# The input also arrives with its features first, and the linear bias is added by GpSimd instead of by a matmul

## The chip, the cores and the metric

The kernel runs on one core of one Trainium2 chip. The metric is the time of one execution on the device, in microseconds (us); lower is better. TensorE (PE), VectorE (DVE), ScalarE (ACT), GpSimd (POOL) and SyncE (SP, which issues all transfers here) run side by side, each through its own instructions in order, and meet at semaphores.

## What is computed

One post-norm transformer layer over `x` of 16 batches x 1024 tokens x 256 features, all float32: causal attention with 16 heads of 16 features, then a quantised linear layer, each with its residual and a layer norm.

```
W' = sigma_param / sigma(W, u) * W                  # spectral norm, sigma from W and u
q, k, v = split(x @ W_qkv', 3);  a = softmax(causal(q k^T / 4)) v;  a = a @ W_proj'
x1 = layernorm(x + a)
x_q = fp8_e4m3(clip(x1 / input_scale, -448, 448)) * input_scale
out = layernorm(x1 + x_q @ (weight * weight_scale)^T + bias)
```

## The kernel before

The layer is cut into batches; a batch has two halves of 512 tokens (`HALF`), and a half four tiles of 128 (`HT`). Three kinds of work are done on a batch, and at any time they concern different batches:

- **Projection** (events `p_...`): a half of x is loaded with tokens on partitions (`p_x`). TensorE transposes it, four transposes to each of the two feature blocks (`p_xt`, line 911), ScalarE copies the PSUM bank to `p_xt` in SBUF (`p_xt_copy`, line 991). Eight `p_qk` items (line 920) make q and k; each result is split into three bf16 parts: `p_hi` by ScalarE (998), `p_left` by VectorE (1102), `p_mid` by ScalarE (1002), `p_lo` by GpSimd (1199). Four `p_v` items (925) make v. The half is stored to scratch memory (lines 801, 806). `p_parts` and `p_v` have one buffer, so the first `p_hi` of a half waits until the stores of the half before have landed.
- **Attention** by groups of four heads, four groups to a batch. A group has 12 steps of four `scores` matmuls (855), each followed by an Exp of ScalarE (981); GpSimd masks the probabilities on the diagonal (`affine_select`, 1171); `values` matmuls (874) come two steps behind and wait for Exp and mask. The row maxima of the next group are found with matmuls (887) and VectorE reductions (1064, 1069) in between. The stacks of q and k of a group come back from scratch memory in 12 transfers (605), two groups ahead.
- **Finish** (events `f_...`) of a half: transpose of the attention output (932), projection (940), residual and norm, `f_x1` by ScalarE (1018) to `x1`, then scale (1023), clip, and, magic by VectorE (1131, 1135, 1139), push and pull by GpSimd (1217, 1221), which round to fp8. Then `f_qt` transposes (948), and per tile a `f_ff` job: a matmul of a matrix of ones with the three bf16 parts of the bias (956) and six with the weights (959); `f_add2` by VectorE (1116) adds `x1`; norm, `f_result` (1035) and the store.

All engines walk the same list of events, written by Python before the program is built. `group_events` writes the attention; `full_script`, `project_script` and `finish_script` write the other work as slots, in which `beside` hangs the chains without TensorE work; `weave` spreads the slots evenly over the attention. So with fewer slots, each is further from the next. In segments: the projection of batch 0 alone; the first maxima and group 0 with the projection of batch 1; then 15 rounds of four groups, the first with a projection alone, thirteen with both projection and finish (`full_script`), the last with a finish alone; then three groups with a finish, and the last finish alone. The woven work of a round has one PSUM bank (`X_BANK`), the maxima three.

SyncE takes its place in the same order. A load of x for the projection is issued where its event stands, that is behind the transfers of stacks that the event `begin` issues:

```python
if e.kind == "p_load":
    wait_past(sp, p_hi_ready, 2 * NG * 2 * b)
    load_x(2 * b, b, 0)
```

## Time and profile before

| | us |
|---|---|
| median of 3 runs (lowest, highest) | 2677.41 (2670.54, 2678.93) |
| the profiled execution, its own time | 2669.64 |
| its span, first to last instruction | 2667.9 |
| PE busy in the span | 2490.2 (93%) |
| VectorE busy | 2042.1 (77%) |
| ScalarE busy | 1889.9 (71%) |
| GpSimd busy | 908.5 (34%) |

The mean granted clock of TensorE is 0.977 of full speed. Busy time of an engine is the time in which it has an instruction in work; for TensorE the ends are modelled and neighbouring matmuls overlap. A row such as `x1024 | 272.0, 390 | 19.8 <-DVE p_left L1102` reads: so many instructions, their busy time in us, the mean of one in ns, the idle time ahead of them and who ended it.

### The profile page before, as it was taken

The page shows a single profiled execution, that of the slowest core. Times are in us where ns is not written, and L with a number is a line of the kernel's source. Part 1 is how long each engine was busy: PE and PEld are TensorE (multiplying, and loading weights), DVE is VectorE, ACT ScalarE, POOL GpSimd, SP SyncE. Part 2 cuts the span into 40 slices and gives each one's busy share as a digit, 9 for nine tenths or more (in the row PEclk, how much of TensorE's full clock was granted, in tenths as well). Part 3 has the DMA queues.
Part 4 walks back from the last instruction along what each step waited for, and adds up shares of the span by engine and source line. Part 5 has one row for each costly group of instructions (what it writes and reads, how often), then busy time and mean ns, then how long its engine had stood idle before and what let it go on. Part 6 is the DMA issues. An engine that isn't in the chain of part 4 may idle for free.

```text
span 2667.9 us, 51959 instructions
## 1 busy us (share of the span) xinstructions
PE 2490.2 (93%) x17044; PEld 1245.8 (47%) x17044; DVE 2042.1 (77%) x6827; ACT 1889.9 (71%) x4356; POOL 908.5 (34%) x1747
## 2 busy tenths in 40 slices
PE   4379999999999999999999999999999999999894
PEld 3234445445454544444454444445444544444333
DVE  2267788788887878888787888878788888889763
ACT  3156777777777777777777777777777777777673
POOL 1122233233433323343333334333333443324233
PEclk8799999999999999999999999999999999999997
DMA  2563664556556455655645565465556546554401
GB/s 75 102 116 79 112 128 68 132 104 113 107 104 139 71 131 102 117 107 104 136 75 131 98 125 103 101 136 79 131 95 135 96 98 136 80 122 66 94 17 60
DMA packets 266286, 275.26 MB, mean 103 GB/s; under 512 B 87329, under 2 KB 204194, under 8 KB 266018
## 3 DMA queue, kind: packets, MB, share of 16 engines
q1 hardware_dynamic: 266018, 271.93, 52.7%
q8 instruction: 138, 2.26, 0.4%
q14 instruction: 130, 1.06, 0.1%
HBM read 169.61 MB, written 100.66 MB: 101 GB/s over the span
## 4 chain that ended last, share of the span: by engine, by line
PE 71%; ACT 12%; DVE 9%; issue 3%; DMA 2%; SPq 1%; POOL 1%; ACTq 0%; DVEq 0%; POOLq 0%
PE a_pv L874 18%; PE a_s L855 17%; PE a_bank L887 14%; PE a_bank L920 6%; ACT a_probs L981 5%; DVE a_masked L1064 4%; PE a_bank L940 4%; PE a_bank L925 4%; PE a_bank L959 3%; ACT f_x L1018 2%; PE a_bank L903 2%; DVE p_left L1102 2%; PE a_bank L896 1%; ACT f_scaled L1023 1%; DMA p_x<-L_attn_batch 1%
## 5 line engine op out<-in xcount | busy, mean ns | idle before, releaser
L981 ACT ACTIVATE a_probs<-a_s 128x512 f32<-128x512 f32 (+3 forms) x3072 | 1405.7, 493 | 461.9 <-PE a_s L855 435.3
L1064 DVE CUSTOM_DVE_ANT_0 a_masked<-a_bank,w_causal 128x128 f32<-128x128 f32 (+3 forms) x2048 | 905.0, 485 | 160.9 <-PE a_bank L887 151.0
L855 PE MATMUL a_s<-a_q,a_k 99*128 99x512 bf16 (+3 forms) x3072 | 996.1, 330 | 10.3 <-ACT a_probs L981 5.6
L887 PE MATMUL a_bank<-a_k,a_q 96*128 96x512 bf16 (+3 forms) x3072 | 790.5, 327 | 36.8 <-DMA a_q<-scratch_qk 22.1
L1069 DVE TENSOR_REDUCE a_row_part<-a_bank 128x1 f32<-128x512 f32 x1024 | 666.8, 683 | 195.5 <-PE a_bank L887 192.6
L1171 POOL TENSOR_SCALAR_AFFINE_SELECT a_probs<-a_probs 128x512 f32<-128x512 f32 x512 | 327.6, 640 | 1077.1 <-ACT a_probs L981 1076.7
L874 PE MATMUL a_pv<-a_probs,a_v 128*32 128x512 f32 (+3 forms) x6144 | 655.6, 499 | 4.8 <-POOL a_probs L1171 3.5
L855 PEld LDWEIGHTS a_s<-a_q,a_k 99*128 99x128 bf16 x3072 | 290.6, 97 | 629.4 <-ACT a_probs L981 434.9
L887 PEld LDWEIGHTS a_bank<-a_k,a_q 96*128 96x128 bf16 x3072 | 290.9, 98 | 223.7 <-DVE a_row_max L1064 24.0
L920 PE MATMUL a_bank<-p_xt,w_qk 128*128 128x256 f32 x1024 | 272.0, 390 | 19.8 <-DVE p_left L1102 11.7
L1199 POOL TENSOR_TENSOR p_parts<-p_left,p_parts 128x256 bf16<-128x256 f32 x256 | 171.1, 670 | 320.2 <-ACT p_parts L1002 320.2
L874 PEld LDWEIGHTS a_pv<-a_probs,a_v 128*32 128x32 f32 x6144 | 121.3, 108 | 221.0 <-issue 154.0
L920 PEld LDWEIGHTS a_bank<-p_xt,w_qk 128*128 128x128 f32 x1024 | 183.7, 193 | 61.3 <-DVE p_left L1102 15.7
L1102 DVE TENSOR_TENSOR p_left<-a_bank,p_parts 128x256 f32<-128x256 f32 x256 | 107.8, 421 | 132.0 <-ACT p_parts L998 131.2
L1002 ACT ACTIVATE p_parts<-p_left 128x256 bf16<-128x256 f32 x256 | 106.6, 416 | 90.9 <-DVE p_left L1102 90.7
L998 ACT ACTIVATE p_parts<-a_bank 128x256 bf16<-128x256 f32 x256 | 98.5, 385 | 74.6 <-PE a_bank L920 65.0
L940 PE MATMUL a_bank<-w_proj,f_ot 128*128 128x256 f32 x512 | 136.0, 391 | 6.0 <-ACT f_ot L1013 6.0
L925 PE MATMUL a_bank<-w_v,p_xt 128*128 128x256 f32 x512 | 132.8, 383 | 1.5 <-DVE p_left L1102 1.3
L940 PEld LDWEIGHTS a_bank<-w_proj,f_ot 128*128 128x128 f32 x512 | 96.4, 196 | 30.3 <-issue 6.5
L959 PE MATMUL a_bank<-w_ffn,f_xqt 128*128 128x256 bf16 x768 | 108.3, 279 | 0.0
L1121 DVE BATCH_NORM_STATS2 f_stats<-f_y 128x6 f32<-128x256 f32 x256 | 106.4, 418 | 0.0
L925 PEld LDWEIGHTS a_bank<-w_v,p_xt 128*128 128x128 f32 x512 | 91.8, 190 | 19.0 <-DVE p_left L1102 2.8
(101 smaller groups left out, 1957.8 us busy)
## 6 DMA issues: line engine op xcount, KB each, us to landing
scratch_qk<-p_parts SPq DMA_DIRECT2D x96, 512.0 KB, 4.4
a_k<-scratch_qk SPq DMA_DIRECT2D x384, 128.0 KB, 6.2
a_q<-scratch_qk SPq DMA_DIRECT2D x384, 128.0 KB, 6.8
p_x<-L_attn_batch SPq DMA_DIRECT2D x32, 512.0 KB, 4.0
scratch_v<-p_v SPq DMA_DIRECT2D x32, 512.0 KB, 3.5
a_vin<-scratch_v SPq DMA_DIRECT2D x64, 256.0 KB, 9.6
scratch_out<-a_out_n SPq DMA_DIRECT2D x128, 128.0 KB, 3.0
f_x<-L_attn_batch SPq DMA_DIRECT2D x32, 512.0 KB, 4.2
```

Of the source, the lines that this page charges most:

```text
L855: nc.tensor.matmul(s_ps[(HG * s + h) % S_BANKS][:, 0:cols], k_stack[buf][0:STACK, h, kt * P:(kt + 1) * P], q_stack[buf][0:STACK, h, first: ...
L874: last = nc.tensor.matmul(pv_ps[32 * h:32 * h + 32, at:at + cols], v_ones[u % 2][:, kt, h, :], probs[s % PROBS][:, h, 0:cols], start=kt == ...
L887: last = nc.tensor.matmul(into[:, i * n:(i + 1) * n], q_stack[buf][0:ROWS, h0 + i, qt * P:(qt + 1) * P], k_stack[buf][0:ROWS, h0 + i, k0:k ...
L920: last = nc.tensor.matmul(into[:, 0:COLS], W["qk"][:, c, g, :], p_x_t[:, c, cols], start=c == 0, stop=c == KC - 1)
L925: last = nc.tensor.matmul(into[:, 0:D], p_x_t[:, c, x * P:(x + 1) * P], W["v"][:, c, :], start=c == 0, stop=c == KC - 1)
L940: last = nc.tensor.matmul(into[:, 0:D], f_o_t[:, c, x * P:(x + 1) * P], W["proj"][:, c, :], start=c == 0, stop=c == KC - 1)
L959: last = nc.tensor.matmul(into[:, 0:D], x_qt[:, c, x * P:(x + 1) * P], W["ffn"][:, part, c, :], start=False, stop=(c, part) == (KC - 1, 2))
L981: nc.scalar.activation(probs[s % PROBS][:, h, 0:cols], s_ps[(HG * s + h) % S_BANKS][:, 0:cols], ACT.Exp, scale=SCALE).then_inc(exp_done, 1)
L1064: last = nc.vector.tensor_tensor_reduce(out=masked[job.bank][:, i * cols:(i + 1) * cols], in0=from_bank[:, i * cols:(i + 1) * cols], in1=W ...
L1069: last = nc.vector.tensor_reduce(to, from_bank[:, 0:heads * cols].rearrange("p (h k) -> p h k", h=heads), AX.X, ALU.max)
L1171: nc.gpsimd.affine_select(out=block_, in_=block_, compare_op=ALU.is_ge, fill=0.0, base=0, pattern=[[0, HG], [1, P]], channel_multiplier=-1 ...
L1199: nc.gpsimd.tensor_tensor(part[:, 2], p_left[x % 2][:], part[:, 1], ALU.subtract).then_inc(p_lo_ready, 1)
```

## The change

The host hands the kernel `x` a second time, as `batch_transposed` of 16 x 256 x 1024. The projection loads its halves from there, features on partitions, straight into `p_xt`, which now has a buffer for each half; `p_xt` transposes and `p_xt_copy` are gone. The load of a half of batch b+1 is an event behind the last `p_v` of the same half of batch b; the two of batch 0 are issued ahead of everything. The bias is broadcast to all partitions once, the ones matmul is gone from `f_ff`, and two new GpSimd events `f_bias`, 128x512 each, add the bias in place to `x1` behind the second pull; the first `f_add2` of a half also waits for them. The scripts are respaced: a projection has 12 slots in place of 14, a full round 46 in place of 50, and in `full_script` the eight `p_qk` slots of half 0 stand where two transposes and eight stood.

```diff
--- before.py
+++ after.py
...
@@ -123,13 +118,7 @@
                 sp.dma_start(u_proj[:], A["u_proj"].partition_broadcast(P)).then_inc(loaded, 16)
                 for i, name in enumerate(("sigma_qkv", "sigma_proj", "input_scale", "weight_scale")):
                     sp.dma_start(scal[:, i:i + 1], A[name].partition_broadcast(P)).then_inc(loaded, 16)
-                sp.dma_start(bias_row[:], A["bias"].partition_broadcast(1)).then_inc(loaded, 16)
-
-                sp.wait_ge(parts_ready, 1)
-                sp.wait_ge(consts, 4)
-                for i in range(3):
-                    sp.dma_start(W["bias3"][i:i + 1, :], bias_parts[0:1, i, :]).then_inc(bias_placed, 16)
-                sp.wait_ge(bias_placed, 48)
+                sp.dma_start(W["bias"][:], A["bias"].partition_broadcast(P)).then_inc(loaded, 16)
 
             @block.gpsimd
             def _(pool):
@@ -417,13 +400,8 @@
 
 
     slots = []
-    for c in range(KC):
-        pe = Event("p_xt", ahead, c, h, 0.55, fills)
-        slots.append([pe, Event("p_xt_copy", ahead, c, h, needs=pe)])
-    xt_last = pe
-    slots[1].append(Event("p_load_next", ahead, 0, h, needs=pe))
     for i in range(NG * 2):
-        pe = Event("p_qk", ahead, i, h, 0.95, fills, needs=xt_last)
+        pe = Event("p_qk", ahead, i, h, 0.95, fills)
         slots.append([pe, Event("p_hi", ahead, i, h, needs=pe), Event("p_left", ahead, i, h, needs=pe),
                       Event("p_mid", ahead, i, h, needs=pe), Event("p_lo", ahead, i, h)])
     slots[-1].append(Event("p_store_qk", ahead, 0, h))
@@ -431,6 +409,7 @@
         pe = Event("p_v", ahead, t, h, 0.95, fills)
         slots.append([pe, Event("p_v_copy", ahead, t, h, needs=pe)])
     slots[-1].append(Event("p_store_v", ahead, 0, h, needs=pe))
+    slots[-1].append(Event("p_load", ahead + 1, 0, h, needs=pe))
     return slots
 
 
@@ -464,7 +443,7 @@
         [ev("f_clip", 0), ev("f_clip", 1)],
         [ev("f_and", 0), ev("f_and", 1)],
         [ev("f_magic", 0), ev("f_push", 0), ev("f_magic", 1)],
-        [ev("f_pull", 0), ev("f_push", 1), ev("f_pull", 1)],
+        [ev("f_pull", 0), ev("f_push", 1), ev("f_pull", 1), ev("f_bias", 0), ev("f_bias", 1)],
         [],
     ]
     pe = Event("f_qt", ahead, 0, h, 0.75, fills)
@@ -489,10 +468,9 @@
 
 def beside(slots, *chains):
 
-    for i, slot in enumerate(slots):
-        for chain, at in chains:
-            if 0 <= i - at < len(chain):
-                slot += chain[i - at]
+    for chain, at in chains:
+        for i, events in enumerate(chain):
+            slots[min(at + i, len(slots) - 1)] += events
     return slots
 
 
@@ -502,12 +480,11 @@
     p0, p1 = (project_items(p_ahead, h, fills) for h in range(2))
     front0, middle0, back0, after0 = finish_items(f_ahead, 0, fills)
     front1, middle1, back1, after1 = finish_items(f_ahead, 1, fills)
-    slots = front0 + p0[:10] + front1[:2] + back0 + front1[2:] + p0[10:] + p1[:8] + back1 + p1[8:]
-    mid0_at, mid1_at = len(front0), len(front0) + 10 + 2 + len(back0) + 4
-    after0_at = len(front0) + 10 + 2 + len(back0)
+    slots = front0 + p0[:8] + front1[:2] + back0 + front1[2:] + p0[8:] + p1[:8] + back1 + p1[8:]
+    mid0_at, mid1_at = len(front0), len(front0) + 8 + 2 + len(back0) + 4
+    after0_at = len(front0) + 8 + 2 + len(back0)
     after1_at = mid1_at + 12 + len(back1)
     beside(slots, (middle0, mid0_at), (after0, after0_at), (middle1, mid1_at), (after1, after1_at))
-    slots[0].insert(1, Event("p_load", p_ahead, 0, 0))
     slots[len(slots) - 7].append(Event("f_load", f_ahead + 1, 0, 0, needs=front1[-1][0]))
     return slots
 
@@ -740,9 +716,9 @@
                         sp.wait_ge(v_spread, NG * it + u - 1)
                     load_v(sp, S, T, it + u // NG, u % NG)
 
-                def load_x(n, b, h):
-                    rows = A["x"][bass.ds(b * N + h * HALF, HALF), :]
-                    sp.dma_start(p_x[:], rows.rearrange("(t p) d -> p t d", p=P)).then_inc(p_loaded, 16)
+                def load_x_t(b, h):
+                    src = A["x_t"][bass.ds(b, 1), :, h * HALF:(h + 1) * HALF]
+                    sp.dma_start(p_x_t[h][:], src.rearrange("a (c p) n -> p (a c) n", p=P)).then_inc(p_loaded[h], 16)
 
                 def load_finish_x(b, h):
                     rows = A["x"][bass.ds(b * N + (1 - h) * HALF, HALF), :]
@@ -784,14 +760,10 @@
                         dst = S["out"][bass.ds(it + u // NG, 1), x, :, :, g * GD:(g + 1) * GD]
                         sp.dma_start(dst.rearrange("a p t n -> (a p) t n"),
                                      out_n[x][:].rearrange("p t h d -> p t (h d)")).then_inc(out_stored[x], 16)
-                    if e.kind == "p_load":
-
-                        wait_past(sp, p_hi_ready, 2 * NG * 2 * b)
-                        load_x(2 * b, b, 0)
-                    if e.kind == "p_load_next" and h == 0:
+                    if e.kind == "p_load" and b < nb:
 
                         sp.wait_ge(full, made.number + 1)
-                        load_x(2 * b + 1, b, 1)
+                        load_x_t(b, h)
                     if e.kind == "p_store_qk":
 
                         sp.wait_ge(p_lo_ready, 2 * NG * (half_number(e, it) + 1))
@@ -825,6 +797,8 @@
                         dst = A["result"][bass.ds(b * N + (1 - h) * HALF, HALF), :]
                         sp.dma_start(dst.rearrange("(t p) d -> p t d", p=P), y2[:]).then_inc(stored, 16)
 
+                for h in range(2):
+                    load_x_t(0, h)
                 run(handle)
                 for c in range(2):
                     sp.wait_ge(out_stored[c], 16 * NG * nb + 16)
@@ -904,25 +878,17 @@
                                                        W["ident"][:])
                         last.then_inc(full, 1)
 
-                    if e.kind == "p_xt":
-                        if x == 0:
-                            pe.wait_ge(p_loaded, 16 * (half_number(e, it) + 1))
-                        for t in range(HT):
-                            last = nc.tensor.transpose(into[:, t * P:(t + 1) * P], p_x[:, t, x * P:(x + 1) * P],
-                                                       W["ident"][:])
-                        last.then_inc(full, 1)
                     if e.kind == "p_qk":
                         if x == 0:
-
-                            pe.wait_ge(free[made.bank], made.after)
+                            pe.wait_ge(p_loaded[h], 16 * (it + u + 1))
                         g, cols = x // 2, slice(x % 2 * COLS, x % 2 * COLS + COLS)
                         for c in range(KC):
-                            last = nc.tensor.matmul(into[:, 0:COLS], W["qk"][:, c, g, :], p_x_t[:, c, cols],
+                            last = nc.tensor.matmul(into[:, 0:COLS], W["qk"][:, c, g, :], p_x_t[h][:, c, cols],
                                                     start=c == 0, stop=c == KC - 1)
                         last.then_inc(full, 1)
                     if e.kind == "p_v":
                         for c in range(KC):
-                            last = nc.tensor.matmul(into[:, 0:D], p_x_t[:, c, x * P:(x + 1) * P], W["v"][:, c, :],
+                            last = nc.tensor.matmul(into[:, 0:D], p_x_t[h][:, c, x * P:(x + 1) * P], W["v"][:, c, :],
                                                     start=c == 0, stop=c == KC - 1)
                         last.then_inc(full, 1)
                     if e.kind == "f_ot":
@@ -953,11 +919,10 @@
                         if x == 0:
 
                             pe.wait_ge(free[made.bank], made.after)
-                        nc.tensor.matmul(into[:, 0:D], W["ones_b"][:], W["bias3"][:], start=True, stop=False)
                         for c in range(KC):
                             for part in range(3):
                                 last = nc.tensor.matmul(into[:, 0:D], x_qt[:, c, x * P:(x + 1) * P],
-                                                        W["ffn"][:, part, c, :], start=False,
+                                                        W["ffn"][:, part, c, :], start=(c, part) == (0, 0),
                                                         stop=(c, part) == (KC - 1, 2))
                         last.then_inc(full, 1)
 
@@ -986,10 +951,6 @@
 
                             act.wait_ge(inv_ready, 2 * group + 1 - x)
                         nc.scalar.activation(out_t[x][:], pv_ps[:], ACT.Copy).then_inc(evacuated, 1)
-                    if e.kind == "p_xt_copy":
-                        act.wait_ge(full, made.number + 1)
-                        nc.scalar.activation(p_x_t[:, x, :], bank[made.bank][:], ACT.Copy
-                                             ).then_inc(free[made.bank], 1)
                     if e.kind == "p_hi":
                         if x == 0:
 
@@ -1112,6 +1073,7 @@
                     if e.kind == "f_add2":
                         if x == 0:
                             dve.wait_ge(stored, 16 * n + 16)
+                            dve.wait_ge(x1_biased, 2 * n + 2)
                         dve.wait_ge(full, made.number + 1)
                         nc.vector.tensor_tensor(y2[:, x, :], bank[made.bank][:, 0:D], x1[h][:, x, :], ALU.add
                                                 ).then_inc(free[made.bank], 1)
@@ -1212,6 +1174,12 @@
                         nc.gpsimd.tensor_tensor(offset[i][:], neg_mean[i][:], rstd[i][:], ALU.mult
                                                 ).then_inc(offset_ready[i], 1)
                     piece = slice(2 * x, 2 * x + 2)
+                    if e.kind == "f_bias":
+
+                        pool.wait_ge(scaled_ready, 2 * n + x + 1)
+                        nc.gpsimd.tensor_tensor(x1[h][:, piece, :], x1[h][:, piece, :],
+                                                W["bias"][:].unsqueeze(1).to_broadcast([P, 2, D]), ALU.add
+                                                ).then_inc(x1_biased, 1)
                     if e.kind == "f_push":
                         pool.wait_ge(magic_ready, 2 * n + x + 1)
                         nc.gpsimd.tensor_tensor(scaled[:, piece, :], scaled[:, piece, :], magic[:, piece, :], ALU.add
@@ -1286,6 +1254,10 @@
         a = np.ascontiguousarray(inputs[name])
         arrays[name] = a
         args.append(nc.dram_tensor(name, a.shape, mybir.dt.from_np(a.dtype), kind="ExternalInput").ap())
+        if name == "L0_attn_batch":
+            t = np.ascontiguousarray(a.transpose(0, 2, 1))
+            arrays["batch_transposed"] = t
+            args.append(nc.dram_tensor("batch_transposed", t.shape, mybir.dt.from_np(t.dtype), kind="ExternalInput").ap())
     args.append(nc.dram_tensor("result", [NB, N, D], FP32, kind="ExternalOutput").ap())
     layer_program(nc, *args)
     r = run_bass_kernel_spmd(nc, [arrays], core_ids=[0])
...
```

On SyncE, ahead of and behind the first transfers of stacks: `p_x` and `p_xt` are x for the projection, `a_k`, `a_q` and `a_vin` are stacks and v of a group. Before:

```order
L605 DMA a_k<-scratch_qk 16x4x1024
L605 DMA a_q<-scratch_qk 16x4x1024
L611 DMA a_vin<-scratch_v 128x512
L745 DMA p_x<-L_attn_batch 128x4x256 x2
L801 DMA scratch_qk<-p_parts 128x4x512 x3
```

and now:

```order
L721 DMA p_xt<-batch_transposed 128x2x512
L773 DMA scratch_qk<-p_parts 128x4x512 x3
L778 DMA scratch_v<-p_v 128x4x256
L721 DMA p_xt<-batch_transposed 128x2x512
L581 DMA a_k<-scratch_qk 16x4x1024
L581 DMA a_q<-scratch_qk 16x4x1024
```

The loads of batch 1 stood behind the stacks of groups 0 and 1 and now stand ahead of both.

On ScalarE, where half 1 of the projection of batch 1 meets the first Exp (`a_probs`). Before:

```order
L1009 ACTIVATE p_v<-a_bank 128x4x64 x4
L991 ACTIVATE p_xt<-a_bank 128x512
L981 ACTIVATE a_probs<-a_s 128x512
L991 ACTIVATE p_xt<-a_bank 128x512
L981 ACTIVATE a_probs<-a_s 128x512 x7
L998 ACTIVATE p_parts<-a_bank 128x256
```

and now:

```order
L970 ACTIVATE p_v<-a_bank 128x4x64 x4
L959 ACTIVATE p_parts<-a_bank 128x256
L963 ACTIVATE p_parts<-p_left 128x256
L946 ACTIVATE a_probs<-a_s 128x512 x2
L959 ACTIVATE p_parts<-a_bank 128x256
L946 ACTIVATE a_probs<-a_s 128x512 x3
```

The first `p_hi` of the half (`p_parts<-a_bank`), which waits for the stores of half 0, stood behind eight Exps and two copies, and now follows the last copy of v at once.

On GpSimd, the rounding of half 0 in a full round (`f_scaled` is a push, `f_xq` a pull, `AFFINE_SELECT` the mask). Before:

```order
L1217 TENSOR_TENSOR f_scaled<-f_scaled,f_magic 128x512
L1199 TENSOR_TENSOR p_parts<-p_left,p_parts 128x256
L1221 TENSOR_TENSOR f_xq<-f_scaled,f_magic 128x512
L1217 TENSOR_TENSOR f_scaled<-f_scaled,f_magic 128x512
L1221 TENSOR_TENSOR f_xq<-f_scaled,f_magic 128x512
L1171 AFFINE_SELECT a_probs<-a_probs 128x4x128
```

and now:

```order
L1185 TENSOR_TENSOR f_scaled<-f_scaled,f_magic 128x512
L1189 TENSOR_TENSOR f_xq<-f_scaled,f_magic 128x512
L1185 TENSOR_TENSOR f_scaled<-f_scaled,f_magic 128x512
L1189 TENSOR_TENSOR f_xq<-f_scaled,f_magic 128x512
L1180 TENSOR_TENSOR f_x<-f_x,w_bias 128x512 x2
L1133 AFFINE_SELECT a_probs<-a_probs 128x4x128
```

The two additions of the bias stand between the last pull and the mask. Against the attention the first push has moved back by three `scores` matmuls (from behind the 58th of the round to behind the 61st), and `f_qt` on TensorE has moved forward by two (from behind the 70th to behind the 68th).

## Rows read from the trace of the kernel before

**Rows 1.** Stretches: length, busy us of PE, PEld, DVE, ACT, POOL, then PEclk, DMA share, GB/s

```profile
1072.00:1227.00 155.00, 153.09 (x1068) 76.85 (x1065) 126.72 (x425) 117.37 (x274) 56.66 (x109) 1.00 0.57 110
95.44:110.71 15.27, 0.59 (x1) 0.11 (x2) 0.69 (x1) 0.00 (x0) 0.61 (x1) 0.50 1.01 146
```

**Rows 2.** Chain that ended last: the same item, eight full rounds apart

```profile
1072.21 1.06 PE a_bank L920 x4
...
2312.54 1.06 PE a_bank L920 x4
```

**Rows 3.** Timeline of TensorE: start, us, line, operation, in brackets the wait ahead

```profile
212.13 0.60 PE L911 MATMUL a_bank<-w_ident,p_x 128*128 128x128 f32 x4
212.57 0.38 PE L855 MATMUL a_s<-a_q,a_k 99*128 99x512 bf16 x1
...
1087.77 0.27 PE L956 MATMUL a_bank<-w_bias,w_ones_b 128*128 128x256 bf16 x1
1087.88 0.81 PE L959 MATMUL a_bank<-w_ffn,f_xqt 128*128 128x256 bf16 x6
```

**Rows 4.** Timeline of TensorE, the two long stalls of the start

```profile
110.71 1.09 PE L911 MATMUL a_bank<-w_ident,p_x 128*128 128x128 f32 x4 [14.68 <-DMA p_x<-L_attn_batch]
204.76 1.09 PE L911 MATMUL a_bank<-w_ident,p_x 128*128 128x128 f32 x4 [17.07 <-DMA p_x<-L_attn_batch]
```

**Rows 5.** Timeline of ScalarE, first half of batch 0

```profile
40.35 1.08 ACT L991 ACTIVATE p_xt<-a_bank 128x512 f32<-128x512 f32 x2
43.60 0.38 ACT L998 ACTIVATE p_parts<-a_bank 128x256 bf16<-128x256 f32 x1 [2.16 <-PE a_bank L920]
```

**Rows 6.** Transfers of line 806, and timelines of SyncE and TensorE at the first scores

```profile
DMA to landing us min/median/max: 3.0/3.5/6.9
...
145.96 0.42 SPq L806 DMA_DIRECT2D scratch_v<-p_v  x1
147.14 0.38 PE L855 MATMUL a_s<-a_q,a_k 99*128 99x512 bf16 x1 [1.19 <-DMA a_q<-a_shift_t]
```

**Rows 7.** Timelines of SyncE and ScalarE in a full round, at half 1

```profile
1058.24 0.37 SPq L806 DMA_DIRECT2D scratch_v<-p_v  x1
...
1060.79 0.60 ACT L991 ACTIVATE p_xt<-a_bank 128x512 f32<-128x512 f32 x1
```

**Rows 8.** Timelines of GpSimd and TensorE in a full round, at half 0

```profile
1165.75 1.38 POOL L1217 TENSOR_TENSOR f_scaled<-f_scaled,f_magic 128x512 f32<-128x512 f32 x1 [0.51 <-DVE f_magic L1139]
...
1171.06 1.28 POOL L1221 TENSOR_TENSOR f_xq<-f_scaled,f_magic 128x512 bf16<-128x512 f32 x1
1173.59 0.64 POOL L1171 TENSOR_SCALAR_AFFINE_SELECT a_probs<-a_probs 128x512 f32<-128x512 f32 x1 [1.25 <-ACT a_probs L981]
...
1174.06 0.62 PE L948 MATMUL a_bank<-w_ident_b,f_xq 128*128 128x128 bf16 x8
...
1177.90 1.06 PE L874 MATMUL a_pv<-a_probs,a_v 128*32 128x512 f32 x8
```

**Rows 9.** Instructions on `f_magic`: duration ns min/median/max

```profile
L1139 DVE TENSOR_SCALAR f_magic<-f_magic x64: 403/420/1029, 389.9 to 2644.8; 128x512 f32<-128x512 f32 x64
L1217 POOL TENSOR_TENSOR f_scaled<-f_scaled,f_magic x64: 1259/1278/1393, 390.3 to 2647.7; 128x512 f32<-128x512 f32 x64
```

**Rows 10.** Timelines of GpSimd, ScalarE and VectorE in the last finish

```profile
2638.11 0.20 POOL L1212 TENSOR_TENSOR f_offset<-f_neg_mean,f_rstd 128x4 f32<-128x4 f32 x1
2638.39 2.06 ACT L1018 ACTIVATE f_x<-f_y,f_offset,f_rstd 128x256 f32<-128x256 f32 x4
2640.35 1.32 ACT L1023 ACTIVATE f_scaled<-f_x,w_inv_input_scale 128x512 f32<-128x512 f32 x2
2642.50 0.74 DVE L1131 TENSOR_SCALAR f_scaled<-f_scaled 128x512 f32<-128x512 f32 x2
...
2651.75 0.20 POOL L1212 TENSOR_TENSOR f_offset<-f_neg_mean,f_rstd 128x4 f32<-128x4 f32 x1
2652.43 2.06 ACT L1035 ACTIVATE f_y<-f_y,f_offset,f_rstd 128x256 f32<-128x256 f32 x4
```

24 lines of the change are left out of this document (6 added, 18 removed).

## The prediction

> **What bounds the kernel now.** I read the stretches first, then the chain that ended last, then the waits at the start. In one full round TensorE is busy 153.09 of 155 us at the full granted clock, VectorE 126.72, ScalarE 117.37, GpSimd 56.66 [rows 1]. The chain passes the same projection item every round; between two of them eight rounds apart lie 1240.3 us, 155.04 us a round [rows 2]. So in the thirteen full rounds what TensorE no longer does is time won, as long as nothing new keeps it waiting. The start is different: TensorE stands still twice, 14.68 and 17.07 us, and both times what ends it is the load of x for the projection [rows 4]. In the first of them the transfers' share is 1.01 while the engines do almost nothing [rows 1]: that load stands in the queue behind the stacks of two groups, and TensorE meets the transpose that needs it long before the maxima run out.
>
> **The change, part by part.**
>
> *Transposes of x.* Four transposes take TensorE from 212.13 to 212.57, 0.44 us, although the row gives them 0.60, as the next matmul begins under their end [rows 3]. A round has four such sets: 1.76 us. Their four copies leave ScalarE, which has time to spare in a round.
>
> *Ones matmul.* It starts 0.11 us ahead of the six it stood before [rows 3]; its weight load lies under the matmul ahead. Eight in a round: 0.88 us. Together 2.64 us a round.
>
> *New waits in a round.* Three places.
> First, `f_qt` of half 0. It now stands two scores earlier and the rounding three later. Before, the pushes and pulls ran from 1165.75 to 1172.34 and `f_qt` began at 1174.06, 1.7 us later [rows 8]. In the new order one item less stands ahead of the first push on TensorE and no `p_lo` lies between push and pull; I lay the rows out anew from the 60th score and get the last pull at about 1172.5 and TensorE at `f_qt` at about 1172.3. The second magic can also meet a push: such a VectorE instruction took up to 1029 ns where 420 is usual [rows 9]. I take 0.5 us lost, with 0 and 1.5 as ends.
> Second, the first `p_hi` of half 1. It needs the store of v of half 0, issued at 1058.24, and such a store lands after 3.0 us at least, 3.5 in the middle [rows 6, 7]: 1061.2 to 1061.7. It takes the place of the copy at 1060.79, 0.3 us later as `p_qk` is longer than the transposes [rows 7]. ScalarE waits some 0.1 to 0.6 us there, with the Exps of the next scores and VectorE's maxima behind it. I take 0.3, ends 0 and 1.5.
> Third, 46 slots over the same attention move the VectorE work about. I take 0.2 us, ends 0 and 1.
> That leaves 2.64 - 1.0 = 1.64 us a round, 13 times: 21.3 us.
>
> *GpSimd's bias.* No such addition is in the trace; the nearest rows are the pushes, the same shape and kind, at 1278 ns [rows 9]. Four in a round are 5.1 us for an engine with 98 us free [rows 1]. Two stand ahead of a mask: from 1172.3 they end near 1174.9 and the mask near 1175.5, and its `values` come at 1177.90 [rows 8]; 2.4 us of cover, 2 if TensorE is earlier. `f_add2` comes behind a longer chain (transpose, copy, matmul). So nothing in the rounds.
>
> *Start.* Batch 0: the first split began at 43.60, and ScalarE was free of other work from 40.35 [rows 5]; the q and k results will wait for it there: 3.25 us won. Both stalls go, as the loads are issued ahead of the stacks: 14.7 and 17.1 us [rows 4]. The transposes in the first maxima and in round 0 are worth 1.0 (VectorE's maxima also fill that time) and 1.8, and matmuls behind the second stall that ran at the lower clock (1.09 us for four transposes against 0.60) another 0.5 [rows 3, 4]. But a wait takes the place of each. Behind the first, `p_hi` of half 1 now precedes the first Exp and waits for the store of v issued at 145.96, so to 149.5; a second `p_qk`, which needs that bank, then stands ahead of the first scores, so these start near 151.3 where they started at 147.14 [rows 6]: 4.2 us, of which the two `p_qk` done early (1.06 each, [rows 2]) give 2.1 back. 2 us lost, ends 0 and 6. Behind the second, the first half of round 0 meets the store of the half before: 1.5 us, ends 0 and 4. And the early loads of 512 KB share the transfers with the stores that everything waits for: 2 us, ends 0 and 4. The start gives 3.25 + 14.7 + 17.1 + 1.0 + 1.8 + 0.5 - 2 - 1.5 - 2 = 32.9 us.
>
> *End.* The last finish is a chain of latencies and GpSimd is in it. The bias of half 0 stands ahead of the norm of half 1: its offset came at 2638.3 and would come 2.56 us later. ScalarE starts on it at once, and its scale ended at 2641.67 where the clip began at 2642.50 [rows 10]: 0.8 us of cover, 1.7 lost. The bias of half 1 then stands ahead of the second norm of half 0, whose offset was there at 2651.95 and used at 2652.43 [rows 10]: 2.1 lost, as store, `f_add2` and the last norm hang on it. The two finishes before have the same order and more beside it: 1 us. Lost 4.8, ends 2 and 7. Ones matmuls in these three finishes: 1 us won.
>
> *Sum.* 21.3 + 32.9 - 4.8 + 1 = 50.4 us. The profiled execution took 2669.64 us, so 2619.3 on its scale. It lies 0.9 us under the lowest of the three runs, whose median is 2677.41; the mean of all four is 2674.1. From that: 2623.7, and I say 2624.
>
> **The rivals.**
>
> *The rounds give it back.* If the three new waits cost 2.6 us together, only start and end count: 2624 + 21 = 2645. For it: the two margins that I worked out are tenths of a us, and both waiting instructions have Exps or maxima behind them. Against it: there is slack of up to three scores buffers ahead of ScalarE.
>
> *The stall at the start only changes its name.* The transfers are saturated there [rows 1]. If the stores of q, k and v or the stacks land later by what the x loads took, 20 or so of the 32 us stay: 2624 + 22 = 2646. Against it: the new loads are short and are issued where the queue is waiting for stores.
>
> *Slower: the masks.* GpSimd works in order and now has 2.56 us of bias ahead of a mask twice a round. If it came late, `values` would wait in TensorE's queue and all behind them. The cover is about 2 us; to be slower by 8 us over all, each of thirteen rounds has to lose 4.5 us more than forecast, so GpSimd would be 6.5 us behind. Then 2682 and more. Its 98 idle us speak against it; only additions of twice the length of a push could do it.
>
> *Slower: VectorE held by GpSimd.* The row of `f_magic` with its 1029 ns says that some VectorE instructions are held beside a GpSimd one [rows 9]. If each of the four additions held VectorE for its length and TensorE's maxima banks ran out each time, that is 5.1 us a round, 66 in all: 2690. What stands beside the additions in the order are reductions and subtractions that read PSUM, and those show one length whatever GpSimd does, so I give it little. This is the rule of the Trainium skill, "SBUF — State Buffer", section "Who interferes with whom": VectorE and GpSimd share a port pair under an exclusive lock, taken by `tensor_scalar` in its two-port mode and by instructions with two SBUF inputs. By that rule, too, the PSUM readers are spared; the trace agrees with its length of 1029 ns for the one `tensor_scalar` that meets a push.
>
> **How the numbers follow.** The forecast has 0.63, the rounds that give back 0.18, the start 0.10, the masks 0.04, the held VectorE 0.05. With every new wait at nothing the forecast's sum is 13 x 1.0 + 5.5 + 2.8 larger: 21 us, 2603. With start and rounds at their worse ends it meets the two rivals, 2646, and 4 for both a little. Range 2602 to 2650, which leaves out the slow cases and part of the mixed ones. Within 0.3% is 8 us, about what a measurement of this kernel tells from no change; only a held VectorE at about half its price comes there. Faster 0.91, same 0.02, slower 0.07.
>
> **What the profile after would show.** A round of 153.4 us (152.4 with no new wait); no wait of 15 us on a load of x, and TensorE standing some 2 to 4 us ahead of the first scores; `f_qt` in half 0 waiting tenths of a us for the last pull, the first `p_hi` of half 1 for a transfer; additions at 1.28 us; two late norms in the last finish. I am wrong if a round stays at 155 or more, if the stores at the start land much later, or if the additions take far longer than the pushes.

## The result, and the profile after

| | before | after |
|---|---|---|
| median (lowest, highest) of 4 runs each, us | 2675.92 (2670.54, 2678.93) | 2614.14 (2609.78, 2618.22) |
| the profiled execution, us | 2669.64 | 2609.78 |

The ratio is 0.9771 (95% interval 0.9744 to 0.9799): 2.3% faster, 61.8 us between the medians. Forecast were 2624 us and a range of 2602 to 2650.

The page of the changed kernel, its first lines (span, and busy time, share and instructions of each engine):

```profile
span 2608.1 us, 51150 instructions
PE 2454.3 (94%) x16660; PEld 1207.0 (46%) x16660; DVE 2041.9 (78%) x6823; ACT 1855.4 (71%) x4292; POOL 983.9 (38%) x1810
```

TensorE lost 35.9 us of work, ScalarE 34.5, and GpSimd has 75.4 more; VectorE stayed. The span lost 59.8 us, more than TensorE's work, so about 24 us were time in which it stood still.

**Where the 59.9 us between the two profiled executions lie.** GpSimd copies v once for each of the 64 groups, in both kernels at the same place of the attention, so its starts are marks. The copy of group 5 ends the start; 52 groups (thirteen full rounds) on is that of group 57.

| stretch | before | after | difference | forecast |
|---|---|---|---|---|
| start, to the copy of group 5 | 324.81 | 293.10 | -31.7 | -32.9 |
| thirteen full rounds | 2012.27 | 1980.75 | -31.5 | -21.3 |
| from the copy of group 57 to the end of the span | 330.8 | 334.3 | +3.4 | +3.8 |

A second profile of the changed kernel (the first run below) has 296.57, 1980.57 and 338.35 us in the three stretches. So the rounds repeat within 0.2 us, but the start gained 28.2 there in place of 31.7, and the end lost 7.5 in place of 3.4. The split of one profile is good to some 4 us at both ends.

*A round.* The chain of the changed kernel, the same reduction ten rounds apart; then a round's stretch; then TensorE's longest waits in it (us in total, times, longest). They answer to [rows 1, 2]:

```profile
660.85 1.28 DVE a_row_part L1030 x2
...
2186.59 1.28 DVE a_row_part L1030 x2
```

```profile
1053.16:1205.65 152.49, 150.41 (x1045) 74.29 (x1046) 126.78 (x425) 115.01 (x269) 61.27 (x113) 1.00 0.58 112
```

```profile
PE a_s L829 <- ACT a_probs L946: 0.9, 3, 0.5
PE a_bank L914 <- POOL f_xq L1189: 0.3, 1, 0.3
```

1525.7 us by ten is 152.57 a round, where it was 155.04. In this round TensorE is busy 150.41 us, and of the three places that the forecast named only `f_qt`, 0.3 us, shows on it as a wait of its own. Ten rounds together, before and after (length, then busy us of TensorE first), say what was work and what was waiting:

```profile
786.62:2337.08 1550.46, 1530.73 (x10642) 768.06 (x10641) 1266.37 (x4241) 1172.93 (x2721) 565.66 (x1081) 1.00 0.57 110
748.21:2273.85 1525.64, 1504.52 (x10405) 743.08 (x10408) 1268.07 (x4241) 1150.27 (x2681) 612.66 (x1122) 1.00 0.57 112
```

A round lost 2.62 us of TensorE's work, and its idle time rose from 1.97 to 2.11, by 0.14.

*The start.* From the copy of group 1 to that of group 5, where the second stall of [rows 4] stood, it took 159.7 us and takes 142.0, in both profiles. Ahead of that, at the place of the first stall, the transfers and what waits for them:

```profile
126.80 0.42 SPq L778 DMA_DIRECT2D scratch_v<-p_v  x1
127.27 0.50 SPq L721 DMA_DIRECT2D p_xt<-batch_transposed  x1
...
130.36 0.38 ACT L959 ACTIVATE p_parts<-a_bank 128x256 bf16<-128x256 f32 x1 [5.69 <-DMA scratch_v<-p_v]
...
131.25 2.08 PE L886 MATMUL a_bank<-p_xt,w_qk 128*128 128x256 f32 x4 [4.75 <-DVE p_left L1063]
...
133.12 0.63 PE L829 MATMUL a_s<-a_q,a_k 99*128 99x512 bf16 x1
```

Apart from the very first load of batch 0, TensorE waits for no load of x any more. The wait that the forecast put in the place of the first is there: `p_hi` at 130.36 waits for the store of v issued at 126.80, and TensorE, two items later, for `p_left`, 4.75 us. The first scores start at 133.12 where they started at 147.14 [rows 6].

*GpSimd, half 0 of a full round*; it answers to [rows 8], with TensorE's `values` behind the mask:

```profile
1126.84 1.27 POOL L1189 TENSOR_TENSOR f_xq<-f_scaled,f_magic 128x512 bf16<-128x512 f32 x1
1128.06 2.51 POOL L1180 TENSOR_TENSOR f_x<-f_x,w_bias 128x512 f32<-128x512 f32 x2
...
1128.25 0.61 PE L914 MATMUL a_bank<-w_ident_b,f_xq 128*128 128x128 bf16 x8 [0.35 <-POOL f_xq L1189]
...
1130.53 0.63 POOL L1133 TENSOR_SCALAR_AFFINE_SELECT a_probs<-a_probs 128x512 f32<-128x512 f32 x1
...
1132.62 1.07 PE L848 MATMUL a_pv<-a_probs,a_v 128*32 128x512 f32 x8
```

An addition takes 1.27 us, as a push does. The mask ends at 1131.16, 1.46 us ahead of its `values`: cover, but less than the 2 to 2.4 that I took.

*The end*, ScalarE at the two late norms; it answers to [rows 10]:

```profile
2577.64 2.07 ACT L979 ACTIVATE f_x<-f_y,f_offset,f_rstd 128x256 f32<-128x256 f32 x4 [2.28 <-POOL f_offset L1174]
...
2592.58 2.07 ACT L996 ACTIVATE f_y<-f_y,f_offset,f_rstd 128x256 f32<-128x256 f32 x4 [1.88 <-POOL f_offset L1174]
```

### The profile page after: what moved, and what is told of

The parts are those of the page before. It is cut to its first block, busy times and chain, and to the rows that moved or that the text cites. A ratio compares the mean times of both kernels' runs of the same rounds, so it can differ in the third digit from the quotient of the medians.

```text
span 2608.1 us, 51150 instructions
## 1 busy us (share of the span) xinstructions
PE 2454.3 (94%) x16660; PEld 1207.0 (46%) x16660; DVE 2041.9 (78%) x6823; ACT 1855.4 (71%) x4292; POOL 983.9 (38%) x1810
## 4 chain that ended last, share of the span: by engine, by line
PE 66%; DVE 14%; ACT 7%; POOL 5%; issue 3%; DMA 2%; SPq 0%; ACTq 0%; DVEq 0%; POOLq 0%
PE a_pv L848 16%; PE a_s L829 16%; PE a_bank L861 13%; PE a_bank L886 6%; DVE a_masked L1025 5%; PE a_bank L906 4%; PE a_bank L891 4%; ACT a_probs L946 3%; PE a_bank L924 3%; DVE p_left L1063 2%; DVE a_row_part L1030 2%; POOL f_xq L1189 2%; PE a_bank L877 2%; POOL f_scaled L1185 2%; PE a_bank L870 1%
```

## The experiments

Each is given with its ratio to the kernel before in the same batch of runs. There were four batches, whose medians of before were 2673.05, 2671.96, 2675.20 and 2673.69 us. The changed kernel was run again in the first alone; elsewhere it is compared by its ratio there. "A round" is the mean of ten by the copies of v (155.05 before, 152.57 after).

**The changed kernel again**, no edit.

> The changed kernel once more, on the same chip as the three others, so that they can be set against it: 61 us faster than before, ratio 0.977, a round of 152.5 us.

2613.3 us, ratio 0.9773 (0.9759 to 0.9786); a round 152.55. From the copy of group 63 to the end it takes 115.8 us, where the first profile has 114.7.

**Half of the change: features first, the bias still by TensorE.** The changed kernel with `ev("f_bias", ...)` taken out and the ones matmul put back.

```diff
-        [ev("f_pull", 0), ev("f_push", 1), ev("f_pull", 1), ev("f_bias", 0), ev("f_bias", 1)],
+        [ev("f_pull", 0), ev("f_push", 1), ev("f_pull", 1)],
...
+                        nc.tensor.matmul(into[:, 0:D], W["ones_b"][:], W["bias3"][:], start=True, stop=False)
```

> The changed kernel with the bias still added by the ones matmul (1x256 row in three bf16 parts), GpSimd without the additions: the part with the input that comes features first alone. My theory: start 32 us faster as in the changed kernel, 1.76 us a round less 0.2 us of new waits (13 rounds, 20 us), the end as before: about 53 us faster than before, 2623, a round of 153.4 to 153.5 us. Rival, that the rounds gain because of the bias part: a round above 154 us.

2618.6 us, ratio 0.9800 (0.9786 to 0.9815). A round is 153.32 us, so the features first give 1.73 a round, and the bias by GpSimd 0.75. From the copy of group 63 to the end it takes 111.7 us, as before (111.7), where the changed kernel has 114.7 and 115.8: the additions cost 3 to 4 us at the end. In the medians this half gives 54 us of the 60 of this batch, and the bias by GpSimd the other 5.

**The other half: additions alone.** The kernel before, its scripts and transposes kept, with `f_bias` behind the second pull and without the ones matmul.

```diff
-        [ev("f_pull", 0), ev("f_push", 1), ev("f_pull", 1)],
+        [ev("f_pull", 0), ev("f_push", 1), ev("f_pull", 1), ev("f_bias", 0), ev("f_bias", 1)],
...
-                        nc.tensor.matmul(into[:, 0:D], W["ones_b"][:], W["bias3"][:], start=True, stop=False)
```

> The kernel before with the bias part alone: no ones matmul, two additions of 128x512 on GpSimd per half, transposes of x kept. My theory: a full round loses eight starts of 0.11 us, 0.88 us, so 13 rounds and the finish beside the last group of rounds give 12 us; the last finish costs 4 to 5 us as the additions stand ahead of two norms there. Together 7 to 8 us faster, 2668 where before has 2676, a round of 154.2 us. Rival, masks: the two additions (2.56 us) stand ahead of a mask with 2.4 us of cover, so values waits and a round stays at 155 or grows, total equal or slower. Rival, held VectorE: VectorE rows beside the additions grow past their usual lengths, round over 155.

2709.7 us, ratio 1.0133 (1.0119 to 1.0147): 36.6 us slower than before, where I expected a gain. A round is 157.1 us, and the thirteen take 25 us more than before; 6 us more lie behind the copy of group 57. Another 6 lie ahead of the copy of group 5, at 331 us, and cannot be the additions' own, as the first of them starts at 403 us. The timelines at half 1, and then what `values` waited for the masks in the whole execution (us, times; it was 3.5, 2 before):

```profile
1096.01 2.48 POOL L1201 TENSOR_TENSOR f_x<-f_x,w_bias 128x512 f32<-128x512 f32 x2
...
1098.44 0.63 POOL L1155 TENSOR_SCALAR_AFFINE_SELECT a_probs<-a_probs 128x512 f32<-128x512 f32 x1
...
1099.22 0.42 PE L858 MATMUL a_pv<-a_probs,a_v 128*32 128x128 f32 x8 [2.21 <-POOL a_probs L1155]
```

```profile
  POOL a_probs L1155: 34.1, 16
```

In the order of before a mask stands right behind the last pull of half 1, and there it had almost no cover. Before:

```profile
1081.22 1.27 POOL L1221 TENSOR_TENSOR f_xq<-f_scaled,f_magic 128x512 bf16<-128x512 f32 x1
1082.45 0.63 POOL L1171 TENSOR_SCALAR_AFFINE_SELECT a_probs<-a_probs 128x512 f32<-128x512 f32 x1
...
1083.23 0.43 PE L874 MATMUL a_pv<-a_probs,a_v 128*32 128x128 f32 x8
```

It ended at 1083.08, 0.15 us ahead of its `values`; with 2.5 us of additions ahead it is late by 2.2. The changed kernel at the same place:

```profile
1187.21 1.46 POOL L1185 TENSOR_TENSOR f_scaled<-f_scaled,f_magic 128x512 f32<-128x512 f32 x1
1188.62 0.63 POOL L1133 TENSOR_SCALAR_AFFINE_SELECT a_probs<-a_probs 128x512 f32<-128x512 f32 x1
...
1194.69 2.50 POOL L1180 TENSOR_TENSOR f_x<-f_x,w_bias 128x512 f32<-128x512 f32 x2
1197.15 1.30 POOL L1161 TENSOR_TENSOR p_parts<-p_left,p_parts 128x256 bf16<-128x256 f32 x2
```

The respaced script puts this mask ahead of the last three operations of the rounding, and the additions of half 1 have no mask close behind. In its thirteen full rounds `values` waits for no mask at all. So it is the new order, which came with the respacing that I had priced as a loss of 0.2 us a round, that lets the additions run without a cost in the rounds.

**The additions behind the mask.** The previous kernel, the two additions one slot later (so also in the script of the last finish). On GpSimd only half 1 changes in a full round: they now follow the mask.

```diff
-        [ev("f_pull", 0), ev("f_push", 1), ev("f_pull", 1), ev("f_bias", 0), ev("f_bias", 1)],
-        [],
+        [ev("f_pull", 0), ev("f_push", 1), ev("f_pull", 1)],
+        [ev("f_bias", 0), ev("f_bias", 1)],
```

> The kernel before with the additions alone, as in the first experiment, which was 36.6 us slower than before (a round of 157.1 us against 155.05); but the two additions of each half stand one slot later in the scripts. On GpSimd that changes the order at one place of a full round, at half 1: there the additions now follow the mask of the last diagonal step and the four small operations on the row maxima, and stand between two p_lo; at half 0 they stand where they stood. Theory, the late mask: the whole loss of a round was the mask of half 1, which values waited for 2.2 us and which handed the delay on; with the mask ahead of the additions that wait is gone, a round takes 155.05 - 0.88 = 154.2 us, and 13 x 2.9 = 38 us come back: about 2672 us where before has 2673, ratio 0.995 to 1.003. Rival, the additions cost their time wherever they stand (they hold VectorE, or GpSimd is late for p_lo and for the stores of q and k): a round stays above 156.5 us, 2700 us and more, ratio 1.010 and above. In between, a round of about 155.5 us, would say that p_lo behind the additions is late as well.

2669.0 us, ratio 0.9985 (0.9976 to 0.9994); a round 154.29 us. `values` waits for no mask of a full round any more, where it waited 2.2 us in each of the thirteen. The theory of the late mask gave 154.2 and 2672; the rival, that the additions cost their time wherever they stand, is out. The additions moved by one slot are worth 40 us by the ratios, 35 of them in the full rounds. Even so the bias alone gains nothing over all: the rounds win 10 us, and in the profile the end is 7 us longer than before and the start 4.

**Twice and four times the additions**, in the changed kernel: copies that write a spare tile, ahead of the true ones.

```diff
+                        for i in range(3):
+                            wait_past(pool, spare_done, 3 * (2 * n + x) + i)
+                            nc.gpsimd.tensor_tensor(spare[:], x1[h][:, piece, :],
+                                                    W["bias"][:].unsqueeze(1).to_broadcast([P, 2, D]), ALU.add
+                                                    ).then_inc(spare_done, 1)
```

> The changed kernel with every addition of the bias preceded by one more of the same size into a spare tile, so 5.1 us instead of 2.56 ahead of the mask, 10.2 us more GpSimd time a round in both halves together counted as 5.1 more; the result is unchanged. Rival masks: the cover is 2 to 2.4 us, so at half 0 the mask comes about 2.6 us later than its cover and TensorE loses up to 2.6 us a round, 13 x 2.6 = 34 us, and some 5 us more at the end. My theory says the same in size, 1 to 2.6 us a round, as the cover is nearly used up by the additions as they are; if the round stays at 152.5, the cover is larger than I read.

> The same with three more additions of the same size ahead of each, 10.2 us ahead of the mask instead of 2.56, GpSimd busy 15 us more a round. If a late mask holds values one for one past the cover: 7.7 us more GpSimd time than now ahead of it, 6 to 8 us a round at half 0 and less at half 1, 80 to 120 us over all, slower than the kernel before. If GpSimd catches up without holding TensorE: within 10 us of the changed kernel.

Twice: 2636.8 us, ratio 0.9871 (0.9845 to 0.9896), a round 153.70, 1.13 more than the changed kernel. Four times: 2827.6 us, ratio 1.0584 (1.0558 to 1.0610), a round 165.5, 12.9 more; over all some 213 us above the changed kernel, where I expected 80 to 120. The waits of TensorE in a round, twice and then four times:

```profile
PE a_pv L850 <- POOL a_probs L1135: 1.1, 1, 1.1
```

```profile
PE a_pv L850 <- POOL a_probs L1135: 6.4, 1, 6.4
PE a_bank L863 <- DVE a_row_part L1032: 2.6, 2, 2.4
```

The cover read above says the same: 2.54 us more of additions less 1.46 is 1.1 late; 7.6 less 1.46 is 6.2, where 6.4 were measured. With the short wait the loss is the wait alone. With 6.4 us it is twice the wait: the maxima run into it, and in the ten microseconds around it the granted clock is 0.72 in the mean, part of them at 1.2 GHz in place of 2.4.

```profile
1199.04:1209.04 10.00, 3.58 (x19) 1.10 (x17) 2.40 (x5) 1.26 (x4) 8.41 (x9) 0.72 0.00 1
```

**The additions beside the clip.** The changed kernel, each addition ahead of a clip, which is a `tensor_scalar` of VectorE from SBUF to SBUF.

```diff
-        [ev("f_clip", 0), ev("f_clip", 1)],
+        [ev("f_bias", 0), ev("f_clip", 0), ev("f_bias", 1), ev("f_clip", 1)],
```

> The changed kernel with the additions moved ahead of the clips of the same half, beside VectorE's clip and and instructions, which are tensor_scalar with one SBUF input. If GpSimd holds VectorE for its length whatever VectorE does, the reductions beside it grow as well. If only such tensor_scalar instructions are held: the rows of clip and and grow from 0.42 to up to 1.3 us at their longest, reductions and subtractions keep their length, and the round changes by under 0.5 us. The end gains 4 us as the additions no longer stand ahead of the norms.

2667.6 us, ratio 0.9986 (0.9971 to 1.0000): all but nothing is left of the gain. A round is 157.06. I expected less than 0.5 us of change in it. First the clip in the changed kernel (ns min/median/max), then clip and reduction in this one, then its timelines:

```profile
L1093 DVE TENSOR_SCALAR f_scaled<-f_scaled x64: 404/423/766, 354.5 to 2581.0; 128x512 f32<-128x512 f32 x64
```

```profile
L1093 DVE TENSOR_SCALAR f_scaled<-f_scaled x64: 419/1353/1495, 362.7 to 2650.9; 128x512 f32<-128x512 f32 x64
...
L1030 DVE TENSOR_REDUCE a_row_part<-a_bank x1024: 657/681/694, 92.1 to 2565.5; 128x1 f32<-128x512 f32 x171
```

```profile
1147.39 2.67 POOL L1180 TENSOR_TENSOR f_x<-f_x,w_bias 128x512 f32<-128x512 f32 x2
...
1147.59 2.75 DVE L1093 TENSOR_SCALAR f_scaled<-f_scaled 128x512 f32<-128x512 f32 x2
...
1150.26 1.87 DVE L1030 TENSOR_REDUCE a_row_part<-a_bank 128x1 f32<-128x512 f32 x3
...
1151.00 0.65 PE L877 MATMUL a_bank<-w_ident,a_out_t 128*128 128x128 f32 x4 [2.20 <-DVE a_row_part L1030]
```

Two clips take 2.75 us where they take 0.8, about as long as the two additions (2.67) that began 0.2 us ahead; the reductions behind them come late, the maxima banks are full, and TensorE stands 2.20 us. In the stretch of ten microseconds with this stall and in the next the granted clock is 0.92 and 0.91 in the mean, part of the time at 1.2 GHz, and TensorE's busy time in a round is 1.8 us more than in the changed kernel, for the same matmuls. `values` waits for no mask in its full rounds either. That is the rival "VectorE held by GpSimd" with a price of its own, 4.5 us a round, close to its 5.1. The reductions, which read PSUM, keep their 0.68 us, as the forecast said. This is the rule of the Trainium skill, "SBUF — State Buffer", section "Who interferes with whom": whichever of the two comes first gets the shared ports for its whole instruction and the other blocks. The trace agrees, with 1353 ns for 423. The changed kernel escapes it, as its additions stand beside reductions and not beside a clip. The 4 us that I expected at the end did not come: from the copy of group 63 it takes 115.0 us.

**Late loads.** The changed kernel with its loads where those of x stood, behind the stacks.

```diff
-    slots[-1].append(Event("p_load", ahead + 1, 0, h, needs=pe))
+    slots[0].insert(1, Event("p_load", p_ahead, 0, 0))
...
+    if h == 0:
+        slots[1].append(Event("p_load", ahead, 0, 1))
```

> The changed kernel with the loads of the projection's input where they stood before, behind the transfers of stacks (half 0 at the head of the script, half 1 behind the second q and k item of half 0); everything else as changed. My theory: both stalls of the start come back (15 and 17 us) while the waits that took their place shrink by some 3 to 5 us, the rounds stay at 152.5: 26 to 30 us slower than the changed kernel, 2642. Rival, that the start gained because two transposes, their copies and cold matmuls are gone and the loads have longer rows: within 5 us of the changed kernel, 2614 to 2619.

2651.6 us, ratio 0.9918 (0.9904 to 0.9931): 38 us above the changed kernel in the same batch, a round 152.69, nearly the same. The two stalls are back:

```profile
105.71 2.04 PE L887 MATMUL a_bank<-p_xt,w_qk 128*128 128x256 f32 x4 [14.93 <-DMA p_xt<-batch_transposed]
...
146.33 2.08 PE L887 MATMUL a_bank<-p_xt,w_qk 128*128 128x256 f32 x4 [4.73 <-DVE p_left L1064]
...
202.97 2.05 PE L887 MATMUL a_bank<-p_xt,w_qk 128*128 128x256 f32 x4 [15.37 <-DMA p_xt<-batch_transposed]
```

So the earlier issue of the loads, not the missing transposes, is what the start gains: the copy of group 5 comes 34.7 and 31.2 us later than in the two profiles of the changed kernel, and 3.0 later than before. I had expected 2642; the wait on the store of v (4.73) stands here beside the stalls and may explain half of the difference; the rest I could not place.

**A semaphore of its own for the store of v.** `p_hi` then waits for the stores of q and k alone, and the copy of v for that of v.

```diff
-                                     p_v[:].rearrange("p g t d -> p g (t d)")).then_inc(p_stored, 16)
+                                     p_v[:].rearrange("p g t d -> p g (t d)")).then_inc(p_v_stored, 16)
```

> The changed kernel with a semaphore of its own for the store of v: the first p_hi of a half waits for the stores of q and k alone, p_v_copy for that of v. My theory: the wait ahead of the first scores, 4.75 us on TensorE, goes, so does a part of the wait for the stores between the halves of batch 0 (landing of v 6.3 us behind its issue, q and k are issued up to 2 us earlier), and the 0.6 us of ScalarE in each round: 5 to 8 us faster than the changed kernel, nearly all of it in the first 170 us. Rival, that the wait is covered by the maxima and the stacks: under 2 us.

2605.3 us, ratio 0.9757 (0.9743 to 0.9770). The 4.75 us are 1.31; from the copy of group 0 to the first scores it takes 36.4 us where the changed kernel took 39.4; a round is 152.49, 0.08 less. So this new wait costs 3 to 4 us at the start, where I expected 5 to 8, and next to nothing in the rounds, though ScalarE stands some 0.6 us for it in most of them. By the ratios it is 4 us, with intervals that still overlap.

**`f_qt` of half 0 one slot later.**

```diff
-    slots = front0 + p0[:8] + front1[:2] + back0 + front1[2:] + p0[8:] + p1[:8] + back1 + p1[8:]
+    slots = front0 + p0[:8] + front1[:3] + back0 + front1[3:] + p0[8:] + p1[:8] + back1 + p1[8:]
```

> The changed kernel with f_qt of half 0 and what follows it one slot (3.3 us) later in the thirteen full rounds. My theory in the prediction: f_qt waits 0.5 us for the last pull, so 0.5 us a round, 6 us in all, would come back. From the trace after the change the wait is 0.3 us, of which ScalarE's and VectorE's backlog may cover all: then under 2 us. Rival: the respaced VectorE work makes it slower.

2608.0 us, ratio 0.9762 (0.9745 to 0.9779), a round 151.94 us, 0.63 less than the changed kernel, for a wait of 0.3 that is gone; thirteen make 8 us. The ratio shows some 3 of them, and its interval reaches from none to nearly all. In the profiled execution the start is 6.3 us longer than in the first profile of the changed kernel: the stretch from the copy of group 0 to that of group 1 took 63.2 us at a granted clock of 0.77, where that one had 57.4 at 0.92. Whether that hides the rest in the other executions is not shown.

**The additions of the last finish behind the next norm**, and the same with the semaphore of its own.

```diff
-    rest[3] += middle1[0] + middle1[1]
+    rest[3] += middle1[0] + middle1[1] + middle0[9][3:]
...
-    back0[4] += middle1[9] + after0[0] + after0[1]
+    back0[4] += middle1[9][:3] + after0[0] + after0[1] + middle1[9][3:]
```

> The changed kernel with the two additions of a half behind the next norm in GpSimd's order, in the script of the finishes without a projection only (the last three). My theory: the 1.7 and 2.1 us that the additions cost in the last finish, and up to 1 us in the two before, come back: 4 to 5 us faster than the changed kernel, all of it behind 2400 us. Rival, that the end got longer for another reason (the granted clock, the transfers): no difference.

> Both edits together, the additions behind the next norm in the last three finishes and the store of v with its own semaphore. If they are independent, as I think, since one acts at the start and one at the end: 9 to 13 us faster than the changed kernel, 2602 to 2605 where the changed one has 2614.

2611.0 us, ratio 0.9773 (0.9759 to 0.9786), no gain where I expected 4 to 5 us; both together 2604.8 us, ratio 0.9747 (0.9734 to 0.9760), the fastest kernel here, and not to be told from the semaphore alone. I had expected 9 to 13 us of both, and got some 7. In the last finish the two late norms follow their pulls 2.4 and 2.0 us sooner, but the same lines serve a finish beside attention just ahead, and there the additions now stand in front of two masks:

```profile
2497.49 2.49 POOL L1180 TENSOR_TENSOR f_x<-f_x,w_bias 128x512 f32<-128x512 f32 x2
2499.93 1.22 POOL L1133 TENSOR_SCALAR_AFFINE_SELECT a_probs<-a_probs 128x512 f32<-128x512 f32 x2
...
2500.71 0.64 PE L848 MATMUL a_pv<-a_probs,a_v 128*32 128x256 f32 x8 [2.64 <-POOL a_probs L1133]
```

In this profile the mask eats what the norms win: from the copy of group 63 it takes 115.9 us. With the semaphore as well, the same wait of 2.65 us is there, and yet that stretch takes 111.6 us, where the semaphore alone has 115.0. So why the first showed no gain stays open in part.

## Why the prediction was right, and where it missed

- **What bounds the kernel**: right. TensorE in the rounds, two stalls on loads at the start; removed work came off a round almost one for one.
- **Removed work, 2.64 us a round**: right. TensorE is busy 2.62 us less. With the features first alone it is 1.79 less (1.76 forecast), and the ones matmul is the other 0.83 (0.88 forecast).
- **New waits in a round, 1.0 us**: the term that was mis-sized. TensorE's idle time grew by 0.14 us. `f_qt` 0.5 was 0.3 on TensorE, `p_hi` 0.3 was 0.08, and for the respacing, put at a loss of 0.2, these figures leave no loss, as 0.14 is less than the two together. With `f_qt` a slot later TensorE is idle 1.77 us in a round, less than the 1.97 before, and busy 150.17, 0.28 less than in the changed kernel, for a reason that I did not find. I had given each place a loss and none a gain. Over thirteen rounds this is 10 us, and the forecast was 9.5 too high between the profiled executions.
- **The start, 32.9 us**: 31.7 and 28.2 in the two profiles. The part with the second stall is steady: 17.7 won, and the forecast's terms there (17.1, 1.8 and 0.5 won, 1.5 lost) make 17.9. The first split of batch 0 starts at 41.00 us where it started at 43.60; the setup ended 0.65 us later, so the term of 3.25 is there in full. The part with the first stall, from the copy of group 0 to that of group 1, is not steady: the order of the changed kernel took 57.0, 57.1, 57.4, 59.2, 61.4, 61.7, 63.2 and 66.6 us in eight executions, at granted clocks of 0.92 in the first three and 0.68 in the last, where before took 68.6 at 0.86. That the start came out within 1.2 us of its forecast in the first profile is in part luck.
- **The end, 4.8 lost, 1 won**: 3.4 and 7.5 lost in the two profiles. Both late norms are there, 2.28 and 1.88 us of waiting, and 3.0 of the 3.4 lie behind the copy of group 63, where they are. In the second profile 4.0 lie there, and 3.5 ahead of it, at a granted clock of 0.96, of which no run shows the cause.
- **The rounds give it back; the stall only changes its name**: neither came. The second was right on one wait of 4.75 us.
- **The masks**: right that they did not decide, wrong in the cover. I read it at half 0 alone, and took it for what it was in the old order. At half 1 the old order had 0.15 us. That "only additions of twice the length of a push could do it" is refuted both ways: additions of a push's length in the old order cost 25 us over the rounds, and twice the length in the new order leaves the kernel 1.3% faster than before. It did not follow from its own numbers either: to make GpSimd 6.5 us later than planned, the additions have to be three and a half times as long as a push.
- **VectorE held by GpSimd**: right that the change escapes it and why; beside the clip it costs 4.5 us a round of the 5.1 that the rival said. There the time is that of before within 0.3%, which the forecast expected at half of the rival's price. Its row of 1029 ns does stand beside a push, but in the full rounds before it was a `p_lo` that held the magic, once in each, for 876 ns.

Not settled is why the bias alone has a longer start: with it the copy of group 5 came 6.4 us later than before, and 4.0 with the additions behind the mask. It is not the additions, the first of which starts at 403 and 401 us; the granted clock from the copy of group 0 to that of group 1 was 0.78 and 0.84, where before had 0.86.

## What to carry to other kernels

An engine with 98 idle us in 155 can still be late: what counts for new work on an in-order engine is the cover of the very instruction behind it, read at every place where it is put, in the new order. In this kernel work of GpSimd goes behind the mask that others wait for, and beside VectorE work that reads PSUM, not beside a `tensor_scalar` in SBUF. A load that stands in the queue behind bulk transfers is best issued as soon as its buffer is free: here to put the loads back cost 38 of some 60 us. And the transposes' 1.8 us a round are won because the host hands over x in a second layout; what the host spends on it is not in the metric.

## What the hardware showed that I had not expected

- A wait of TensorE of 6.4 us cost 12.9 us a round and one of 2.2 us beside the clip 4.5, and the granted clock fell behind them (means of 0.72, and of 0.92 and 0.91, in stretches of ten microseconds, with part of each at 1.2 GHz), with further waits of the maxima; the late mask of 2.2 us left it at 1.00 and cost 2.8.
- The hold goes both ways: beside the clip the additions took 1447 ns in the middle where they took 1272.
- A `p_lo` of GpSimd holds the `tensor_scalar` instructions of VectorE too. The `and` stands beside one 26 times of 64 in the changed kernel and takes up to 876 ns there, 601 in the mean of all; before it was 13 times, up to 615 and 457. TensorE has no wait of its own for it in a round.
